# Stage borders without GpSimd's drain, gate-weight splits in step 0, and a reordered last stage

### Which function is being tuned?

```python
xn = _layernorm(x, axis=-1)
s  = (mamba2(xn, ...f) + mamba2(xn[:, ::-1], ...b)[:, ::-1]) * 0.5      # conv, silu, scan, rms norm
# experts: top 8 of 160 by sigmoid(xn @ router.T + bias), weights normalized, times 2.5
h1  = silu(einsum('th,eih->eti', xn, w_gate)); h1w = h1 * combine.T[:, :, None]
ffn = einsum('eti,ehi->th', h1w, w_down) + silu(xn @ w_gate_shared.T) @ w_down_shared.T
out = x + s * silu(ffn)
```

### What was edited?

All six stages' blocks are built with `no_gpsimd_drain=True`. All 8 splits of the gate weights are done in step 0, 4 in its prologue of convolutions and one in each of its 4 units; the decay is computed ahead of the sums of the weights' magnitudes; 22 instead of 17 scatters are out by the end of `prepare`. In the output stage the scale of the rows is computed after the first late fetch instead of the fifth, and VectorE adds the fetched rows of tiles 4 and 5 first of all.

```diff
@@ -64,7 +64,6 @@
 CH = NE * INTER // NCH
 PIECES = 2 * NCH
 
-EARLY_PIECES = 4
 ZERO = GROUP * DM
 
 ZGROUPS = 2
@@ -172,7 +171,7 @@
                  "parts_hi parts_lo logits_ready logits_done dt_ready dt_copied dt_stored probs_done mask_done counts_ready "
                  "rank_ready step consts pool_step table_ready pair_done bound_in bound_ready slots_done")
         S = {n: sem(n) for n in names.split()}
-        block = ctx.enter_context(nc.Block())
+        block = ctx.enter_context(nc.Block(no_gpsimd_drain=True))
 
         def half(t, h):
             return t[:, TPB * h:TPB * (h + 1), :]
@@ -602,8 +601,6 @@
             bound_powers(0, 1)
             V.tensor_scalar(m.gate_back[:], pow2[:], 1.0 / (XSCALE * SUM_TOP), None, ALU.mult)
             V.tensor_scalar(up[:], up[:], SUM_TOP, None, ALU.mult).then_inc(S["scaled"], 1)
-            for i in range(EARLY_PIECES):
-                split_low(nc, m, i, dve)
 
         @block.scalar
         def _(act):
@@ -620,18 +617,13 @@
                     nc.scalar.activation(magnitudes, chunk(m.gate_stage, c), ACT.Abs,
                                          accum_out=part_sum[:, c:c + 1]).then_inc(S["summed"], 1)
 
-            sums(0, NCH // 2)
             act.wait_ge(S["dt_done"], 1)
             act.wait_ge(S["a_done"], 2)
             nc.scalar.activation(decay[:], dt[:], ACT.Exp, scale=a_neg[:, 0:1]).then_inc(S["decay_done"], 1)
-            sums(NCH // 2, NCH)
+            sums(0, NCH)
             for h in range(NBLK):
                 act.wait_ge(S["hs_ready"], h + 1)
                 nc.scalar.activation(hs[:, BLK * h:BLK * (h + 1)], hs_ps[h][:], ACT.Silu).then_inc(S["hs_done"], 1)
-
-            act.wait_ge(S["scaled"], 1)
-            for i in range(EARLY_PIECES):
-                split_high(nc, m, i, act)
 
             for h in range(NBLK):
                 act.wait_ge(S["sh_ready"], h + 1)
@@ -1371,7 +1363,7 @@
                     if j > LATE[0]:
                         pool.wait_ge(S["summed"], TOP * (j - 1 - TILES_ADDED) + k + 1)
                     fetch(nc, m, TOP * j + k, m.landed[k])
-                    if j == LATE[0] and k == TOP // 2:
+                    if j == LATE[0] and k == 0:
                         G.tensor_tensor(mean_eps[:], m.mean_sq[:].rearrange("p d n -> p (d n)"),
                                         m.eps[:].broadcast_to([P, 2 * TILES]), ALU.add).then_inc(S["eps_done"], 1)
                         pool.wait_ge(S["eps_done"], 1)
@@ -1412,6 +1404,9 @@
                 dve.wait_ge(S["gated_done"], j + 1)
                 V.tensor_tensor(res[:, j, :], both[:, j, :], x_sb[:, j, :], ALU.add).then_inc(S["res_done"], 1)
 
+            for j in range(TILES_ADDED, TILES_BESIDE):
+                for k in range(TOP):
+                    add_row(j, k)
             dve.wait_ge(S["rms_done"], 1)
             for j in range(TILES):
                 dve.wait_ge(S["forward_done"], j + 1)
@@ -1419,9 +1414,9 @@
                                        ALU.mult, ALU.add).then_inc(S["both_done"], 1)
             dve.wait_ge(S["both_done"], TILES)
             dve.wait_ge(S["x_loaded"], 16)
-            for j in range(TILES_ADDED):
+            for j in range(TILES_BESIDE):
                 finish(j)
-            for j in range(TILES_ADDED, TILES):
+            for j in range(TILES_BESIDE, TILES):
                 for k in range(TOP):
                     add_row(j, k)
                 finish(j)
@@ -1489,7 +1484,7 @@
         m.gathered = [sem(f"gathered{j}") for j in range(TILES_BESIDE)]
 
         m.landed = [sem(f"landed{n}") for n in range(TOP)]
-        m.scatter_cuts = (2, 17)
+        m.scatter_cuts = (2, 22)
 
         with ExitStack() as early:
 
@@ -1513,8 +1508,7 @@
 
         def split(j, part, eng):
 
-            if j < 0:
-                part(nc, m, PIECES + j, eng)
+            part(nc, m, 4 + j, eng)
 
         m.conv_out = {}
         m.conv_sems = {n: sem("conv_" + n) for n in "u_ready tap0_done tap1_done tap2_done tap3_done out_done".split()}
```

### Where does the old version spend its time?

One profiled execution on the slowest core, in us unless ns is written; L12 is line 12 of the kernel. 1 busy time (PEld: TensorE's weight loads), 2 busy tenths in 40 slices (PEclk: granted clock), 3 DMA queues, 4 the chain that ended last, 5 costly groups with the idle time before them and its releaser, 6 DMA issues. The chain is left out here.

```text
span 381.2 us, 5600 instructions; the slowest of 8 cores (371.1 to 381.2 us)
## 1 busy us (share of the span) xinstructions
PE 198.6 (52%) x1537; PEld 165.4 (43%) x1537; DVE 227.2 (60%) x736; ACT 177.3 (47%) x401; POOL 207.0 (54%) x303
## 2 busy tenths in 40 slices
PE   0763301435697000049988989929879878810000
PEld 0551000422486000048877878927767667700000
DVE  3687544579865000018797895416999997602752
ACT  1500125866544000027788788924677777412000
POOL 4500688148888888601322323317878889848064
PEclk9966555555689555559999999986999999965555
DMA  6999298039511111154566556621111111121111
GB/s 183 331 320 337 69 289 319 21 84 341 209 41 43 41 41 41 34 165 140 171 192 193 168 172 219 220 89 31 47 43 38 39 44 42 42 66 45 49 41 35
DMA packets 35574, 48.03 MB, mean 126 GB/s; under 512 B 5236, under 2 KB 25588, under 8 KB 34516
## 3 DMA queue, kind: packets, MB, share of 16 engines
q1 hardware_dynamic: 26980, 30.25, 26.0%
q0 software_dynamic: 6416, 16.00, 13.3%
q10 hardware_dynamic: 2144, 1.37, 1.5%
HBM read 25.77 MB, written 21.84 MB: 125 GB/s over the span
## 5 line engine op out<-in xcount | busy, mean ns | idle before, releaser
L95 POOL DMA_INDIRECT token_slots<-x_parts,slot x64 | 67.3, 1051 | 56.3 <-issue 24.2
L102 POOL DMA_INDIRECT gate_stage<-token_slots,slot x64 | 61.9, 966 | 35.5 <-DVE moe L1406 12.3
L1198 POOL DMA_DIRECT2D token_slots<-gate_stage x29 | 21.9, 756 | 70.7 <-ACT gate_stage L1289 70.7
L1274 ACT ACTIVATE gate_stage<-ex_xt_ps 128x1024 f16<-128x1024 f16 x31 | 31.7, 1026 | 47.9 <-PE ex_xt_ps L1219 47.9
L1306 DVE SCALAR_TENSOR_TENSOR gate_stage<-code,picked 128x160 f32<-128x160 f32 x64 | 21.2, 380 | 42.9 <-PEq L748 42.9
L1317 DVE SCALAR_TENSOR_TENSOR gate_stage<-place,bound,gate_stage 128x128 f32<-128x128 f32 x116 | 33.0, 347 | 21.2 <-ACT gate_stage L1282 20.9
L1219 PE MATMUL ex_xt_ps<-ident,gate_stage 128*128 128x128 f16 x248 | 19.9, 227 | 43.2 <-DMA gate_stage<-token_slots 43.2
L1219 PEld LDWEIGHTS ex_xt_ps<-ident,gate_stage 128*128 128x128 f16 x248 | 17.3, 102 | 44.6 <-issue 43.6
L1250 PE MATMUL ex_y_ps<-wd,gate_stage 128*128 x232 | 33.1, 286 | 6.2 <-DVE gate_stage L1317 5.9
L1250 PEld LDWEIGHTS ex_y_ps<-wd,gate_stage 128*128 128x128 f32 x232 | 28.1, 191 | 9.3 <-issue 9.1
L88 POOL MEMSET rest<- 128x256 f32 x88 | 28.7, 327 | 0.1
(11 more groups left out here) (237 smaller groups left out, 560.0 us busy)
## 6 DMA issues: line engine op xcount, KB each, us to landing
token_slots<-zero SPq DMA_DIRECT2D x18, 512.0 KB, 13.2
gate_stage<-token_slots SPq DMA_DIRECT2D x33, 256.0 KB, 3.1
token_slots<-gate_stage POOLq DMA_DIRECT2D x29, 256.0 KB, 3.2
gate_stage<-in_w_gate_dram SPq DMA_DIRECT2D x4, 1280.0 KB, 17.0
wd<-in_w_down_dram SPq DMA_DIRECT2D x4, 1280.0 KB, 15.0
token_slots<-x_parts,slot POOLq DMA_INDIRECT x64, 2.2
gate_stage<-token_slots,slot POOLq DMA_INDIRECT x64, 2.6
wg<-in_x_dram SPq DMA_DIRECT2D x2, 256.0 KB, 5.1
```

Of the source, the lines that this page charges most:

```text
L95: nc.gpsimd.indirect_dma_start(out=m.dram.slots, out_offset=bass.IndirectOffsetOnAxis(ap=m.slot[:, k:k + 1], axis=0), in_=m.x_parts[:, k / ...
L102: nc.gpsimd.indirect_dma_start(out=m.fetched[:, k, :], out_offset=None, in_=m.dram.slot_out, in_offset=bass.IndirectOffsetOnAxis(ap=m.slot ...
L1198: pool.dma_start(rows(m.dram.slot_out, k), y[k % NY][:]).then_inc(stored[k % NY], 16)
L1274: nc.scalar.activation(x_t[g % 2][:].rearrange("p s t -> p (s t)"), xt_ps[g % 2][:].rearrange("p s t -> p (s t)"), ACT.Copy).then_inc(S["x ...
```

### How fast was the old version?

| what | value |
|---|---|
| time, median of 3 runs | 381.59 us (380.92 to 385.08) |
| profiled execution | 383.01 us, span of its slowest core 381.2 us |
| spans of the 8 cores | 371.1 to 381.2 us, granted clock 0.756 to 0.769 |
| busy, share of the span | TensorE 52%, VectorE 60%, ScalarE 47%, GpSimd 54% |
| scatter issues of GpSimd (L95) | 64, 67.3 us busy, 1051 ns each |
| fetch issues of GpSimd (L102) | 64, 61.9 us busy, 966 ns each |

### Faster or slower?

Faster: a run takes 7.3% less time than it did.

The changed kernel takes 353.26 us (median of 4 runs, 351.69 to 358.33) against 383.33 us for the kernel before on the same chip (median of 4, 380.92 to 387.32): 0.927 of the time, interval 0.9202 to 0.9338. The ratio goes by the fast runs alone: one run of the changed kernel, that of 358.33 us, was in a slower state, in which cores 0 to 3 show a granted clock of 0.71 to 0.73 and the others 0.78 to 0.79. The forecast was 356 us. Lines of the changed kernel's file lie 1 to 8 lower than before (a scatter is L94 instead of L95, a fetch L101 instead of L102, VectorE's add L1398 instead of L1406).

The account below looks back on a forecast made before the run. The prediction took GpSimd to bound the kernel around the change. Its terms, 6.7 + 3.3 + 2.5 + 3.7 + 10.3 = 26.5 us off, gave 355 us, and 356 with some lost to contention; 8 in 10 between 351 and 364.

Parts of the forecast that it names:

- The drain is the gap at three borders, 3.3, 2.5 and 3.7 us on the path: Borders into the experts, the later steps and the last stage: GpSimd's drain makes the gaps; 3.3, 2.5 and 3.7 us go.
- The scatters end 6.5 to 7 us earlier: Scatters up to the experts: 7.9, about 3.3 and 0.9 us gained, less 5.2, so they end 6.5 to 7 us earlier.
- the 0.9: First border: a gain of 0.9 us, added to the sum for the scatters.
- The second stage ends near 77 us without the splits: End of the second stage: with the splits gone it should come near 77 us, instead of 81.13.
- Five more scatters fill GpSimd's hole, 7.9 us: GpSimd's wait of 13.21 us before step 0: 20 scatters instead of 15 fit, 5 x 1.57 = 7.9 us gained.
- About 10 us off the output stage: Last stage: adds needing no late fetch run while the scale, itself earlier, is computed; about 10 us off the end.
- The other side, issues that grow slower without drains: GpSimd's DMA issues: 34 more scatters at 2.27 us each would add 44 us, giving 399 us; slower had chance 0.03.
- the splits' term: Step 0: four more splits beside scatters cost about 4 x 1.3 = 5 us, entered in the sum as 5.2.

### Why the prediction came out

The main cause of the 0.927 is that GpSimd's chain of scatters and fetches, which sets the order of the stages, lost idle time in three places: ahead of step 0, where more scatters fill its wait, at the borders, where its drain is gone, and in the output stage, where its last fetches no longer wait for VectorE. Each was put into the kernel before alone: the borders without the drain took 369.8 us, the splits and scatters moved 374.07, the output stage reordered 370.71, against 380.85. That is 3.1%, 2.0% and 2.5%, together 7.6%, where the whole change gave 7.3%; the parts add up within their intervals.

- *The drain is the gap at three borders, 3.3, 2.5 and 3.7 us on the path.* Right in place, and in size at the first two. With nothing but the drains gone, the gap from GpSimd's last scatter to the experts' first load fell from 4.37 to 1.03 us, 3.3, and what stayed is the landing of the last scatter, as forecast (0.94 to 0.96 us after GpSimd's end); VectorE's first instruction came 3.9 us earlier, but the stage goes by the loads. From the landing of the experts' last store to the first fetch 1.81 us remained of 4.24, 2.4 less (medians of the cores). Only the third is mis-sized: the stretch from the first fetch to the first late one (that of the output stage), with the border into the output in it, fell from 81.9 to 77.5, 4.4 us instead of 3.7, since GpSimd's first late fetch now follows its last add after 0.16 us in the median.
- *The scatters end 6.5 to 7 us earlier.* They ended 8.9 us earlier in the median of the cores. The sum was 7.9 for five scatters moved, 3.3 for an earlier step 0 and 0.9 for GpSimd's drain at the first border, less 5.2 for the four splits of the gate weights that VectorE now does beside the scatters of step 0. Two terms are wrong, and they partly cancel. The splits, taken at 1.3 us each, cost 2.6 together: what the 64 scatters took beyond 0.97 us each went from 5.1 to 7.6 us. And the 0.9 is counted twice, since GpSimd's own chain now sets the begin of step 0 on six of eight cores, so that it is part of the earlier step 0, which came 3.5 us earlier. By the measured terms it is 7.9 and 3.5 less 2.6, 8.8 us. The splits cost less by where they fall: on every core a scatter that began 0.1 to 1.2 us into a split of 1.54 us ended 0.84 us after the split did. The splits of the prologue began 0.1 us ahead of a scatter and cost 1.3 us (the first of them 0.8), those in the units mostly 0.5 to 1.2 us ahead and cost 0.2 to 0.9. This was not foreseen. The Trainium skill, page "SBUF — State Buffer", section "SBUF: two separate sides", says that GpSimd can't write the descriptors of its DMAs while VectorE runs an instruction that holds the port pair that they share. The trace agrees in that a scatter beside a split takes up to 2.27 us instead of 0.96; that it is this port is not shown here.
- *The second stage ends near 77 us without the splits.* This was worked out on the one core that was read, where it depends on when ScalarE ends the last of its sums of the weights' magnitudes, which wait for loads: at 70.4 us there. With the splits gone and ScalarE the last at the border (17 scatters ahead of it), step 0 began 6.95 us after that sum, against 10.1 in the kernel before; with the sum at 70.4 that gives 77.3, an estimate from these two numbers, so the step holds. In the changed kernel step 0 began at 74.4 us on the same core for two reasons that were not named. The last sum ended at 65.8 us, which is chance; and GpSimd, with 22 scatters and the memset behind the last of them, ended at 73.95 us, 1.8 us after ScalarE, and was the last. In the median of the cores step 0 begins 3.5 us earlier while the last sum ends 1.5 us earlier, so up to 1.5 us of the 8.9 are luck and none of the change.
- *Five more scatters fill GpSimd's hole, 7.9 us.* Right: with 17 instead of 22 ahead of step 0 the changed kernel took 356.19 us, and the scatters ended 5.4 us later, although step 0 began 2.2 us earlier.
- *About 10 us off the output stage.* Right: from the first late fetch to VectorE's last instruction 38.6 us fell to 28.4, and to 28.7 with that reordering alone. With the adds still first but the scale late again 31.0 remain, so the adds moved ahead are most of it.
- *The other side, issues that grow slower without drains.* It did not come: a scatter beside nothing still takes 0.96 us, and with the drains alone gone the 64 scatters took 5.3 us beyond 0.97 us each, against 5.1.

The sum missed by 3 us, 26.5 against 29.5 in the median of the cores: 2.2 by the scatters, luck with the weights among them, and 0.7 by the drain into the output. That the total came so close owes something to the 0.9 counted twice, which took back a third of what the splits' term had too much.

### What carries over to other kernels?

Where one engine's chain of DMAs runs through several stages, read the holes of that engine at each border, and take work that holds up the others out of the stage before; then fill the hole with the chain's own work. A border whose last arrival is GpSimd, with many DMAs issued since the last border, is the place where its drain costs; where GpSimd arrives early it costs nothing (with the drain gone and nothing else changed, step 0 still began 10.2 us after the last sum, 10.1 with it). Put what needs no late data ahead of the wait, not between the late data.

### What did the runs show of the hardware?

- The border's drain of GpSimd took 0.083 to 0.087 us for each indirect DMA issued since the drain before (20 to 47 of them), and 0.087 to 0.089 us for each plain store (27 to 29 of them, with no other instruction of GpSimd between); the gap into the experts is the same on all eight cores within 0.01 us. Into the second stage, with only 2 scatters ahead, GpSimd was idle 1.98 us against 1.04 without the drain, more than this line gives; what that is stays open.
- Without the drain the border does not wait for what GpSimd is still executing: the output stage's first load and VectorE's adds began at 318.29 and 318.32 us, GpSimd's last add of the stage before ran from 318.78 to 319.25. So the border does not order what reads that add's result; ScalarE waits for it by a semaphore of its own here and begins at 319.28.
- The same loads of the gate weights ended at different times on different cores: the last sum on them at 66.0 to 70.4 us in one execution of the kernel before. In the changed kernel GpSimd sets that border on six cores and ScalarE on the two where it ends last, and step 0 begins within 73.0 to 75.7 us on all, against 76.1 to 80.5 before.
